# Local attention: band mask added in PSUM, head choice moved into the output projection, bias and copies moved to ScalarE

## The edit

The band is put into PSUM by a matrix product of an identity with the mask, in float32r, ahead of the score products, which add to it; GpSimd's addition is gone, and VectorE takes the maximum right behind its transpose of the scores. The four heads' results are copied by ScalarE as they are, and four output projections with weights whose other heads' rows are zero sum up in PSUM, in place of VectorE's choice and one projection. ScalarE adds the three biases and makes the high part of the transposed rows; the low part stays on VectorE and stands at the end of its step. The mask constant has 16 columns where it had 32.

```diff
 PE:
+                        for b2 in range(2):
+                            nc.tensor.matmul(SC[:, b2, :], exact_id[:], exact_band[:].unsqueeze(1).broadcast_to([P, 256 // BLK, BLK]),
+                                             start=True, stop=False)
                         for g in range(2):
...
-                                        start=True, stop=True)
+                                        start=False, stop=g == 1)
...
-                        nc.tensor.matmul(AO, wT[:, 3, :], oh[:, (u - 5) % 2, :], start=True, stop=True).then_inc(S["ao_mm"], 1)
+                        for h in range(HH):
+                            last = nc.tensor.matmul(AO, wo[:, h, :], oh[:, (u - 5) % 2, h, :], start=h == 0, stop=h == HH - 1)
+                        last.then_inc(S["ao_mm"], 1)
 VectorE, once, then in its step:
+                for h in range(HH):
+                    last = nc.vector.tensor_scalar(wo[:, h, :], wT[:, 3, :], hh4[:, h:h + 1], None, ALU.mult)
...
-                        vec.wait_ge(S["banded"], m + 1)
-                        nc.vector.reduce_max(mx[:, w, :], sm[:, w, :, :], AX_X).then_inc(S["maxed"], 1)
...
-                            add_bias(t + 1, 0, "q_mm", qp[:], "q_biased")
-                            add_bias(t + 1, 1, "k_mm", kp[:, 1 - slot, PAD:PAD + E], "k_ready")
-                            add_bias(t + 1, 2, "v_mm", vp[:, 1 - slot, PAD:PAD + E], "v_ready")
...
-                        norm.high_by_vector(vec, t - 2, PJ)
-                        norm.low(vec, t - 2, PJ)
...
                         nc.vector.transpose(sm[:, u % 4, :, :].rearrange("p (b x) k -> p b (x k)", b=2),
                                             SC).then_inc(S["keyed"], 1)
+                        vec.wait_ge(S["keyed"], n + 1)
+                        nc.vector.reduce_max(mx[:, u % 4, :], sm[:, u % 4, :, :], AX_X).then_inc(S["maxed"], 1)
...
-                        for h in range(HH):
-                            part = OH[:, :, h * 2 * BLK:(h + 1) * 2 * BLK]
-                            if h == 0:
-                                nc.vector.tensor_scalar(own, part, hh4[:, h:h + 1], None, ALU.mult).then_inc(S["selected"], 1)
-                            else:
-                                vec.wait_ge(S["selected"], (HH - 1) * m + h)
-                                nc.vector.scalar_tensor_tensor(own, part, hh4[:, h:h + 1], own, ALU.mult,
-                                                               ALU.add).then_inc(S["selected" if h < HH - 1 else "oh_copied"], 1)
+                    if q == 3 and live(t - 2, TT - 1):
+                        norm.low(vec, t - 2, PJ)
 GpSimd:
-                        nc.gpsimd.tensor_tensor(s, s, band.unsqueeze(1).broadcast_to([P, 16, KEYS]),
-                                                ALU.add).then_inc(S["banded"], 1)
 ScalarE:
+                def add_bias(t, which, mm, dst, ready):
+                    act.wait_ge(S[mm], t + 1)
+                    nc.scalar.activation(dst, PJ, ACT.Identity, bias=bias[:, which:which + 1]).then_inc(S[ready], 1)
...
+                    if q == 3 and live(t - 2, TT - 1):
+                        norm.high(act, t - 2, PJ)
...
+                        act.wait_ge(S["oh_mm"], m + 1)
...
+                        nc.scalar.activation(oh[:, u % 2, :, :].rearrange("p h (i x) -> p i h x", i=4),
+                                             OH.rearrange("p i (h x) -> p i h x", h=HH), ACT.Copy).then_inc(S["oh_copied"], 1)
```

More of the change, by code:

```diff
@@ L62 @@
 (C_ID, C_HM, C_HH, C_BAND, C_IOTA, C_BASE, C_STEP, C_LE, C_TILE, C_TURN, C_TRI, C_ONE, C_END) = np.cumsum(
-    [0, P, WH, WH // 2, KEYS, EXPERTS, EXPERTS, EXPERTS, EXPERTS * EXPERTS, SLOT_TILES, SLOT_TILES + 1, P, P]).tolist()
+    [0, P, WH, WH // 2, BLK, EXPERTS, EXPERTS, EXPERTS, EXPERTS * EXPERTS, SLOT_TILES, SLOT_TILES + 1, P, P]).tolist()
 def shape_constants():
@@ L72, in shape_constants @@
     c[:, C_HH:C_BAND] = (p[:, None] % (SEQ // 2)) // WD == np.arange(WH // 2)
-    j, t = np.arange(KEYS), p % BLK
-    inside = (j[None] >= t[:, None]) & (j[None] < t[:, None] + WIN)
+    j, t = p % KEYS, np.arange(BLK)
+    inside = (j[:, None] >= t[None]) & (j[:, None] < t[None] + WIN)
     c[:, C_BAND:C_IOTA] = np.where(inside, 0.0, -1e30)
@@ L227, in high @@
         act.wait_ge(self.transposed, t + 3)
-        self.nc.scalar.activation(self.sh.NTh[:, :, t * P:(t + 1) * P], bank.rearrange("p (c n) -> p c n", c=EC),
+        self.nc.scalar.activation(self.sh.NTh[:, :, bass.ds(t * P, P)], bank.rearrange("p (c n) -> p c n", c=EC),
                                   ACT.Copy).then_inc(self.high_done, 1)
[L231 to L234, removed]
     def low(self, vec, t, bank):
@@ L308, in window_attention @@
         vt = sb("wa_vt", [P, 2, 2, P])
-        oh = sb("wa_oh", [P, 2, UNIT_T])
+        oh = sb("wa_oh", [P, 2, HH, UNIT_T])
+        wo = sb("wa_wo", [P, HH, P])
         blank = sb("wa_blank", [P, E])
+        exact_id, exact_band = sb("wa_exact_id", [P, P], F32R), sb("wa_exact_band", [P, BLK], F32R)
         SC = sh.PS[:, 0:2, 0:256]
@@ L320, in window_attention @@
         x_loaded, ctx_loaded = ([part for a, b in LOADS for part in [sem(f"wa_{x}{a}")] * (b - a)] for x in ("x", "ctx"))
-        names = ("const_loaded loaded zeroed padded ct_tr ct_hi ct_lo w_tr w_ready stats aggr veps std rstd normed "
-                 "q_mm k_mm v_mm q_biased q_ready k_ready v_ready sc_mm keyed banded maxed subbed exped summed recip probs "
-                 "rowed vt_mm vt_copied oh_mm selected oh_copied ao_mm x_added").split()
+        names = ("const_loaded loaded zeroed padded ct_tr ct_hi ct_lo w_tr w_ready wo_ready stats aggr veps std rstd normed "
+                 "q_mm k_mm v_mm q_biased q_ready k_ready v_ready sc_mm masks_ready keyed maxed subbed exped summed recip probs "
+                 "rowed vt_mm vt_copied oh_mm oh_copied ao_mm x_added").split()
         S = {x: sem("wa_" + x) for x in names}
@@ L411, in step @@
                             pe.wait_ge(S["keyed"], n)
+                        else:
+                            pe.wait_ge(S["masks_ready"], 2)
                     m, w = n - 3, (u - 3) % 8
@@ L453, in step @@
                             pe.wait_ge(S["x_added"], m)
-                        nc.tensor.matmul(AO, wT[:, 3, :], oh[:, (u - 5) % 2, :], start=True, stop=True).then_inc(S["ao_mm"], 1)
+                        else:
+                            pe.wait_ge(S["wo_ready"], 1)
+                        for h in range(HH):
+                            last = nc.tensor.matmul(AO, wo[:, h, :], oh[:, (u - 5) % 2, h, :], start=h == 0, stop=h == HH - 1)
+                        last.then_inc(S["ao_mm"], 1)
                     m = n - 4
@@ L488, in _ @@
                 nc.vector.tensor_copy(bias[:], PJ[:, 4 * SEQ:4 * SEQ + 4]).then_inc(S["w_ready"], 1)
+                vec.wait_ge(S["w_ready"], 1)
+                for h in range(HH):
+                    last = nc.vector.tensor_scalar(wo[:, h, :], wT[:, 3, :], hh4[:, h:h + 1], None, ALU.mult)
+                last.then_inc(S["wo_ready"], 1)
                 def normalise(t, slot):
@@ L495, in normalise @@
                                             ALU.subtract, ALU.mult).then_inc(S["normed"], 1)
-                def add_bias(t, which, mm, dst, ready):
-                    vec.wait_ge(S[mm], t + 1)
-                    nc.vector.tensor_scalar(dst, PJ, bias[:, which:which + 1], None, ALU.add).then_inc(S[ready], 1)
                 normalise(0, 0)
-                vec.wait_ge(S["padded"], 4)
-                vec.wait_ge(S["w_ready"], 1)
                 def step(n, u, t):
@@ L509, in step @@
                         statistics(2, range(FIRST, TT))
-                    m, w = n - 1, (u - 1) % 4
+                    if q == 3 and live(t + 2, TT) and (not isinstance(t, int) or t >= -1):
+                        normalise(t + 2, slot)
+                    if q == 2 and live(t - 2, TT - 1):
+                        norm.normalise(vec, t - 2, slot)
                     if q == 1 and live(t - 2, TT - 1):
                         vec.wait_ge(S["x_added"], 4 * t - 4)
-                    if live(m, UNITS):
-                        vec.wait_ge(S["banded"], m + 1)
-                        nc.vector.reduce_max(mx[:, w, :], sm[:, w, :, :], AX_X).then_inc(S["maxed"], 1)
[L518 to L521, removed]
-                            add_bias(t + 1, 0, "q_mm", qp[:], "q_biased")
-                        if q == 1:
-                            add_bias(t + 1, 1, "k_mm", kp[:, 1 - slot, PAD:PAD + E], "k_ready")
-                        if q == 2:
-                            if not isinstance(t, int) or t >= 1:
-                                vec.wait_ge(S["vt_mm"], 4 * t)
-                            add_bias(t + 1, 2, "v_mm", vp[:, 1 - slot, PAD:PAD + E], "v_ready")
-                    if q == 3 and live(t + 2, TT) and (not isinstance(t, int) or t >= -1):
-                        normalise(t + 2, slot)
[L532 to L537, removed]
```

(39 more changed lines are left out.)

## The computation

```python
def _L0_xattn_ref(x, cond, Wq, bq, Wk, bk, Wv, bv, Wo, bo):
    B, C, T = x.shape                       # 16, 64, 512
    H, W = (HEADS, WINDOW)                  # 8, 16
    q = _pointwise(Wq, bq, x)
    k = _pointwise(Wk, bk, cond)
    v = _pointwise(Wv, bv, cond)
    k = jnp.pad(k, ((0, 0), (0, 0), (pad_left, pad_right)))
    v = jnp.pad(v, ((0, 0), (0, 0), (pad_left, pad_right)))
    k_win = k[:, :, idx].reshape(B, H, hd, T, W)
    v_win = v[:, :, idx].reshape(B, H, hd, T, W)
    dots = jnp.einsum('bhdt,bhdtw->bhtw', qh, k_win) * scale
    attn = jax.nn.softmax(dots, axis=-1)
    out = jnp.einsum('bhtw,bhdtw->bhdt', attn, v_win)
    return _pointwise(Wo, bo, out.reshape(B, C, T))
...
x = x + _L0_xattn_ref(_layernorm(x), ctx_4096, ...)
x = x + _L0_ffn_ref(_layernorm(x), ...)
x = x + _L1_xattn_ref(_layernorm(x), ctx_4096, ...)
x = x + _L1_ffn_ref(_layernorm(x), ...)
```

## Baseline

| | |
|---|---|
| median of 3 runs | 1188.69 us (1187.8 to 1189.16) |
| profiled execution | 1189.97 us, span 1188.1 us |
| TensorE (PE) busy | 1052.8 us, 89% |
| VectorE (DVE) busy | 713.9 us, 60% |
| ScalarE (ACT) busy | 360.3 us, 30% |
| GpSimd (POOL) busy | 527.5 us, 44% |
| mean granted TensorE clock | 0.905 |

### Profiler output for the unedited kernel

One profiled execution on the slowest core, in us unless ns is written; L12 is line 12 of the kernel. 1 busy time (PEld: TensorE's weight loads), 2 busy tenths in 40 slices (PEclk: granted clock), 3 DMA queues, 4 the chain that ended last, 5 costly groups with the idle time before them and its releaser, 6 DMA issues. The chain is left out here.

```text
span 1188.1 us, 23615 instructions
## 1 busy us (share of the span) xinstructions
PE 1052.8 (89%) x8818; PEld 844.7 (71%) x8818; DVE 713.9 (60%) x1535; ACT 360.3 (30%) x831; POOL 527.5 (44%) x569
## 2 busy tenths in 40 slices
PE   6677876799999987999999999999999999844894
PEld 3344444588888767888888888888888888533683
DVE  4789999644444467656665565556566566750424
ACT  3444463222222243222222222222222222513231
POOL 0655656134222335554455455444544542136545
PEclk8767665599999988999999999999999999886997
DMA  8980000222111002110101101110111100037668
GB/s 313 394 275 3 0 2 2 55 58 85 35 45 47 27 27 72 28 52 29 45 28 47 35 27 53 28 46 28 36 45 28 36 10 1 1 128 232 194 205 257
DMA packets 61601, 90.88 MB, mean 76 GB/s; under 512 B 10376, under 2 KB 23944, under 8 KB 61512
## 3 DMA queue, kind: packets, MB, share of 16 engines
q1 hardware_dynamic: 51912, 68.09, 18.2%
q10 hardware_dynamic: 6624, 12.06, 3.0%
q0 software_dynamic: 2976, 9.44, 2.5%
HBM read 54.45 MB, written 35.13 MB: 75 GB/s over the span
## 5 line engine op out<-in xcount | busy, mean ns | idle before, releaser
L115 PE MATMUL PS<-NTh,W 128*128 128x256 f32 (+2 forms) x688 | 216.7, 315 | 0.0
L116 PE MATMUL PS<-NTl,W 128*128 128x256 f32 (+2 forms) x688 | 213.9, 311 | 0.0
L117 PE MATMUL PS<-NTh,W 128*128 128x256 f32 (+2 forms) x688 | 213.9, 311 | 0.0
L116 PEld LDWEIGHTS PS<-NTl,W 128*128 128x128 f32 (+1 forms) x688 | 131.2, 191 | 7.0
L117 PEld LDWEIGHTS PS<-NTh,W 128*128 128x128 f32 (+1 forms) x688 | 129.2, 188 | 8.6
L115 PEld LDWEIGHTS PS<-NTh,W 128*128 128x128 f32 (+1 forms) x688 | 129.5, 188 | 7.1
L1433 POOL TENSOR_TENSOR W<-ca_raw,W 128x512 fp32r<-128x512 f32 x64 | 82.5, 1290 | 114.7 <-ACT W L1283 114.7
L1371 DVE TENSOR_REDUCE ca_su<-room 128x4 f32<-128x256 f32 x64 | 26.9, 420 | 155.4 <-ACT room L1299 155.4
L1400 DVE TENSOR_TENSOR room<-PS,ca_sinT 64x512 f32<-64x512 f32 (+1 forms) x192 | 115.1, 600 | 2.6
L115 PE MATMUL PS<-W,ca_aTh 128*128 128x512 f32 x256 | 108.0, 422 | 3.2 <-DVE X L1388 3.1
L117 PE MATMUL PS<-W,ca_aTl 128*128 128x512 f32 x256 | 102.4, 400 | 0.0
(11 more groups left out here) (239 smaller groups left out, 2394.6 us busy)
## 6 DMA issues: line engine op xcount, KB each, us to landing
slots<-wa_blank SPq DMA_DIRECT2D x8, 2048.0 KB, 19.5
ca_raw<-in_L_Wq SPq DMA_DIRECT2D x32, 256.0 KB, 2.7
ca_raw<-in_L_Wo SPq DMA_DIRECT2D x32, 256.0 KB, 2.6
rf_raw<-in_experts SPq DMA_DIRECT2D x28, 256.0 KB, 4.1
outs<-wa_blank SPq DMA_DIRECT2D x1, 5888.0 KB, 31.1
room<-slots ACTq DMA_DIRECT2D x23, 256.0 KB, 3.9
outs<-room ACTq DMA_DIRECT2D x23, 256.0 KB
room<-in_L_Wg SPq DMA_DIRECT2D x10, 256.0 KB, 2.8
```

The lines of the kernel that those rows point to most:

```text
L115: nc.tensor.matmul(out, l_hi, r_hi, start=first, stop=False)
L116: nc.tensor.matmul(out, l_hi, r_lo, start=False, stop=False)
L117: return nc.tensor.matmul(out, l_lo, r_hi, start=False, stop=last)
```

## Forecast, written ahead of the run

VectorE was taken to bound the local attention; relieved of 2.1 us a step, it leaves TensorE as limit at 5.2 us. Steps of 5.3 us, 0.45 less in about 24, save 11 us: 1178 us, range 1160 to 1203.

## On the chip

Change in run time: -1.8%.

The kernel after takes 1168.96 us (median of 4 runs, 1166.45 to 1169.78) against 1188.93 us before in the same comparison: a ratio of 0.9824, 95% interval 0.9808 to 0.984, so 20 us or 1.8% faster. The profiled execution has a span of 1166.7 us against 1188.1.

What follows compares the result with a forecast made beforehand.

Steps and rivals of the forecast that it cites:

- the clock: TensorE's granted clock in the local attention: expected near 0.95, from 0.50 to 0.70, as its waits for VectorE close.
- what bounded the stage: VectorE, busy 28.8 to 29.0 of every 30 us from 90 to 210 us; relieved of 2.1 us a step.
- The forecast's way to the other side: Clock stays near 0.67: TensorE needs 6.6 us a step, 0.9 more in 24 steps, kernel 1210 us; slower given 0.26.
- TensorE's sum: TensorE's work per local attention step at the fast clock, added projections and masks included: 5.2 us, nearly without gaps.
- 0.46 + 1.2: Terms of TensorE's step: 0.46 us for one of today's four batches, 1.2 for three more head projections.
- 0.98: Term of TensorE's step: the last of its four batches at the fast clock, 0.98 us.
- 24 equal steps of 5.3 us: Local attention: each of about 24 steps falls from 5.75 to 5.3 us, 0.45 less, 11 us in all.
- the band as a mere relief of an engine that is not full: GpSimd, busy 18 to 19 of 30 us, loses the band's 1.27 us a step; no gain was counted for it.
- the biases and the high part as VectorE's time: Off VectorE's step: three biases in four steps, 0.55 us a step, and one high part in four, 0.17.

## Looking back

### Why the forecast had the direction right and half of the size

The forecast was 1178 us, 11 us less, for these reasons: VectorE bounds the local attention; the change takes 2.1 us from each of its steps; TensorE becomes the limit with 5.2 us at full clock; the clock rises since gaps close. Measured were 1168.96 us against 1188.93, 20 us less (0.9824, interval 0.9808 to 0.984), all of it in the local attention: the feed-forward part begins 23.2 us earlier. Below, a step is the pipeline's work on one unit of 128 time positions; the eight looped steps are the second turn of the hardware loop over steps 8 to 23, and the last seven are those behind it up to the scores of the last unit.

**The main cause.** The gain is VectorE's shorter step, and it needs at least two moves at once: the head choice off VectorE, and GpSimd's addition of the band mask out of the way between VectorE's transpose of the scores and its maximum. The head choice moved alone gave 1188.2 us (0.9974): VectorE was idle for 1.16 us in most steps until the band was added, and its step, 4.19 us of work and 1.16 of waiting, fell from 5.74 us to 5.35 only in eight looped steps, and from 5.36 to 5.21 in the last seven. Everything but the head choice moved gave 1189.5 us (1.0002), or 1185.0 (0.994) with the low part ahead of the choice. Both, with biases and high part left on VectorE, gave 1172.0 us (0.9853), which is five sixths of the gain; in its trace, that of its slowest execution, the gain lies in the last seven steps (4.29 us) and behind them, and the looped ones are as long as before (5.82 us), so these needed the third move, biases and high part, too. This last kernel also had the new order (the maximum right behind the transpose, the low part at the end of the step). The new order alone is not the gain, as the kernel with everything but the head choice moved had it too. The maximum can stand there only because the mask is in PSUM; the band was not timed apart from that order.

**Right: what bounded the stage.** VectorE was busy for 44.17 of the 45.94 us of eight looped steps. Relieved, it is busy for 31.85 of 39.55, and the step falls from 5.74 to 4.94 us, in the last seven steps from 5.36 to 4.21. What it was relieved of was put at 2.1 us a step; its busy time fell by 1.54 (5.52 to 3.98).

**Right: the clock.** About 0.95 was expected, and 0.97 and 1.00 were granted in these steps, after 0.65 and 0.59. Before, TensorE waited up to 2.2 us ahead of the value transposes for VectorE's addition to x; now these waits are at most 0.9 us. With three of the four projections left out the clock still was 0.93 and 0.86, so most of the rise came without the three added ones. The page "TensorE: Matmul & The Clock Gate" of the Trainium skill (section "Part 1: The HAM clock gate") has it that the slow state is the default and that activity releases it; the traces agree, since three more projections in the kernel before raised the clock from 0.65 to 0.93 in eight looped steps. But the clock is not the gain: that kernel took 1197.0 us (1.0075), with VectorE as full as ever and steps as long as before (5.65 and 5.46 us). The forecast's way to the other side, a clock that stays near 0.67, did not come about.

**Wrong: TensorE's sum.** It was put at 5.2 us a step, almost without gaps, as the new limit. TensorE is busy for 32.47 / 8 = 4.06 us of a looped step and 24.80 / 7 = 3.54 of the last ones. The four projections of a unit take 1.15 us, not 0.46 + 1.2, as eight records in a row take far less than four times what two alone take; the two masks, for which the kernel before had no row, take 0.49, not 0.6; the 64 small records of the product with the values take 0.85, not 0.98. The sum also added up records that overlap: in the eight looped steps the groups of records have 37.7 us of busy time together and TensorE has 32.47, 0.65 us a step less. Nor is TensorE the limit: with three of the four projections left out the kernel took 1169.8 us (0.984), and its steps 5.00 and 4.22 us, as long as with them.

This oversized term kept the forecast low, but it also covered for one that was missing. With 4.06 us for TensorE, 3.6 for VectorE and about 4 for ScalarE the same reasoning gives a step of some 4.2 us and, in 24 steps, about 37 us less (an estimate from the forecast's own terms), which is further off than 11. What was put at nothing are the waits of the engines for each other: no engine is full, and a looped step is 0.88 us longer than TensorE's work in it. That the forecast still reached half of the gain is in part luck.

**Wrong: 24 equal steps of 5.3 us.** The last steps gained more than the looped ones, 1.15 against 0.80 us each. Projections, biases and the low part of a row tile come less often in them; that this is the reason is not shown. The steps up to unit 16, which hold the jump of the loop, gained 2.0 us, the next eight 6.4, seven more 8.0 and the rest 6.8: 23.2 us at the start of the feed-forward part, of which 21.4 are left at the end of the profiled execution.

**Wrong: the band as a mere relief of an engine that is not full.** GpSimd was busy 18 of 30 us, so its 1.27 us were counted as nothing. Its load was never the matter: the addition stood in the chain transpose, band, maximum, and only VectorE's other work hid it. By the forecast's reasoning, the head choice alone should have given most of the gain; it gave 0.3%.

**Wrong: the biases and the high part as VectorE's time.** They were 0.72 of the 2.1 us. With them back on VectorE the kernel lost about 3 us of 20 (1172.0 against 1169.0, each against its own runs of before; the intervals of the two ratios overlap). The loss lies in the looped steps, 5.82 us in place of 4.94, and hardly in the last seven, 4.29 in place of 4.21. In the looped ones VectorE was busy for 4.52 us of 5.82, so its load was not the limit: from 90 to 195 us it waited 15.5 us in eight waits for projections, which in turn waited for the low part. It was the order on one engine more than its load.

**What limits a looped step now** was not tried. VectorE, ScalarE and TensorE are each busy for about 4 of its 4.94 us, and the change of a tile takes 6.3 us, through the high part on ScalarE, the low part on VectorE and the next projection.

### What to carry to other kernels

Before an operation is moved off a full engine, look at what that engine will wait for in the time that comes free: an addition on an engine that is far from full can stand in the chain and be hidden by the very work that is moved. Change both, and expect each alone to give little. A higher granted clock alone need not be a gain: here it rose from 0.65 to 0.93 and the steps stayed as long. A run that adds the products and nothing else tells the two apart.

### What the runs showed of the hardware that was not expected

TensorE stands still at the jump back of the loop. In the kernel after, its first projection after the jump starts at 113.20 us, though the low part that it needs was done at 110.44 (109.75 + 0.69):

```profile
109.75 0.69 DVE L234 TENSOR_TENSOR NTl<-PS,NTh 128x512 f32 x1 [0.51 <-ACT NTh L228]
```

```profile
113.20 1.30 PE L379 MATMUL PS<-wa_xn,wa_wT 128*128 128x512 f32 x2 [3.69 <-issue]
```

That is 2.76 us in which it waited for nothing that the profile shows. Counted in the same way, five of the six experiments have 1.3 to 4.4 us at this place; the longest is that of the kernel before with four projections, where the step across the jump is 3.8 us longer than before, about half of the loss. The kernel before and the kernel with the choice back and the low part ahead of it have 0.13 us.

The same two kernels stand apart on the DMA queue that brings instructions: 67 packets in the whole execution, where the other six kernels have 76 or 77. In the eight looped steps behind the jump their DMA engines move 0 and 1 GB/s, those of the others 3. That TensorE waits for the body of the loop to be brought again is argued from this coincidence; no run was made on it. The number of instructions alone does not decide it, as the two kernels with the choice back have the same TensorE program, and one has the wait (1.39 us) and the other not.

VectorE's row normalisation (L211, 128x512 in SBUF) took 1.04 us in five of its six executions from 99 to 193 us of the kernel after and 0.55 in the last. Each of the five ran beside GpSimd's subtraction (at 122.80 us beside that from 122.52 to 123.57), the last beside no GpSimd instruction. With the choice back on VectorE the subtraction falls elsewhere, and all five executions in this stretch took 0.55. GpSimd's instruction took 1.05 us in both cases. So the overlap cost VectorE 0.49 us in a tile; what that is worth in the kernel's time was not tried.
